# Splitting the convolutions of a fused conditional FFN kernel into two parts on TensorE

**Trace summary.** One profiled execution on the slowest core, in us unless ns is written; L12 is line 12 of the kernel. 1 busy time (PEld: TensorE's weight loads), 2 busy tenths in 40 slices (PEclk: granted clock), 3 DMA queues, 4 the chain that ended last, 5 costly groups with the idle time before them and its releaser, 6 DMA issues.

```text
span 124.1 us, 4305 instructions
## 1 busy us (share of the span) xinstructions
PE 112.1 (90%) x1754; PEld 77.7 (63%) x1754; DVE 74.1 (60%) x185; ACT 43.1 (35%) x85; POOL 68.9 (56%) x99
## 2 busy tenths in 40 slices
PE   4988999996998990999999999999999997799990
PEld 1256749652755660776768767777777684587880
DVE  6262858406965880098739847981987378166441
ACT  0423129239267401532264044407322622430210
POOL 6930048963964785018844880776188308966540
PEclk9997568599999999999999999999999999999998
DMA  1998899799676999829386650504223152022023
GB/s 40 216 202 237 238 217 190 189 221 234 162 170 185 239 230 276 164 96 248 106 238 185 157 168 9 174 25 147 86 90 129 46 169 84 0 84 84 28 101 130
DMA packets 11508, 18.60 MB, mean 150 GB/s; under 512 B 1754, under 2 KB 2906, under 8 KB 11490
## 3 DMA queue, kind: packets, MB, share of 16 engines
q1 hardware_dynamic: 10800, 18.17, 56.0%
q10 hardware_dynamic: 498, 0.12, 0.5%
q0 software_dynamic: 192, 0.05, 0.3%
HBM read 14.12 MB, written 4.19 MB: 148 GB/s over the span
## 4 chain that ended last, share of the span: by engine, by line
PE 33%; issue 26%; POOL 24%; DVE 5%; ACT 2%; POOLq 1%; DVEq 0%
PE ps L359 11%; POOL x L876 9%; POOL z_lo L882 9%; POOL rounded L863 6%; PE ps L402 3%; PE ps L387 3%; PE ps L394 3%; PE ps L405 3%; PE ps L336 2%; PE ps L319 1%; DVE delta L633 1%; PE ps L379 1%; PE ps L311 1%; DVE c_scale L617 1%; PE ps L448 1%
## 5 line engine op out<-in xcount | busy, mean ns | idle before, releaser
L876 POOL TENSOR_TENSOR x<-xr,delta 128x512 f32<-128x512 f32 x16 | 18.6, 1165 | 31.1 <-DVE delta L633 28.3
L359 PE MATMUL ps<-xs,conv_st 32*32 32x256 f32 x1280 | 31.2, 428 | 3.1 <-issue 3.1
L359 PEld LDWEIGHTS ps<-xs,conv_st 32*32 32x32 f32 x1280 | 18.9, 108 | 10.4 <-issue 4.4
L882 POOL TENSOR_TENSOR z_lo<-z,z_hi 128x512 fp32r<-128x512 f32 x16 | 20.4, 1276 | 4.8 <-ACT z_hi L774 3.7
L603 DVE TENSOR_REDUCE row_max<-ysb 128x2 f32<-128x512 f32 x16 | 10.8, 681 | 18.4 <-ACT ysb L762 18.3
L774 ACT ACTIVATE z_hi<-z 128x512 fp32r<-128x512 f32 x16 | 10.1, 631 | 32.4 <-DVE z L641 32.3
L762 ACT ACTIVATE ysb<-ps,bias_col 128x256 f32<-128x256 f32 x32 | 13.3, 479 | 15.1 <-PE ps L359 15.1
L394 PEld LDWEIGHTS ps<-mix,x 128*128 128x128 f32 x128 | 16.6, 191 | 2.8 <-POOL x L876 0.6
L402 PE MATMUL ps<-sign,z_hi 128*128 128x512 f32 x60 | 17.6, 415 | 0.4 <-ACT aggb_bc L755 0.4
L387 PE MATMUL ps<-wq,xq 128*128 128x512 f16 x64 | 16.6, 381 | 1.5 <-DVE delta L633 1.2
L394 PE MATMUL ps<-mix,x 128*128 128x128 f32 x128 | 17.1, 276 | 0.1
(11 more groups left out here) (106 smaller groups left out, 97.1 us busy)
## 6 DMA issues: line engine op xcount, KB each, us to landing
xs<-in_x_dram SPq DMA_DIRECT2D x32, 256.0 KB, 5.2
xr<-in_x_dram SPq DMA_DIRECT2D x16, 256.0 KB, 4.2
out_dram<-res SPq DMA_DIRECT2D x15, 256.0 KB, 2.1
q_raw<-in_L_ffn_weight_dram SPq DMA_DIRECT2D x4, 256.0 KB, 3.2
sign_raw<-in_L_ffn_kernel_dram SPq DMA_DIRECT2D x1, 256.0 KB
out_dram<-res SPq DMA_DIRECT2D x2, 128.0 KB, 1.8
w_sb<-in_L_cond_W_dram SPq DMA_DIRECT2D x1, 64.0 KB, 1.8
w_sb<-in_L_cond_W_dram ACTq DMA_DIRECT2D x1, 64.0 KB, 3.8
```

The source lines that it names most:

```text
L359: mm = pe.matmul(Y[r][C * j:C * (j + 1), HL * qs[0]:HL * (qs[-1] + 1)], conv_st[C * r:C * (r + 1), m].rearrange("k o p -> k (o p)"), xs[C ...
L876: nc.gpsimd.tensor_tensor(x1[:, t % NX1, :], xr[:, t % 4, :], delta[:, t % 2, :], ALU.add)\
L882: nc.gpsimd.tensor_tensor(z_lo[:, t % NH, :], z[:, t % 2, :], z_hi[:, t % NH, :].bitcast(F32), ALU.subtract)\
```

**Timings so far.**

| What | Value |
|---|---|
| time, median of 2 runs | 126.16 us (124.84 to 127.49) |
| the profiled execution's own time | 126.21 us |
| its span in the profile | 124.1 us |
| PE busy (share of the span) | 112.1 us (90%) |
| PEld, DVE, ACT, POOL busy | 77.7, 74.1, 43.1, 68.9 us |
| PE busy between 55 and 95 us | 40.00 of 40 us, granted clock 1.00 |
| PE busy between 45 and 55 us | 6.94 of 10 us |
| PE busy between 105 and 110 us | 3.87 of 5 us |
| granted clock, 10 to 15, 15 to 20, 20 to 25 us | 0.56, 0.76, 0.66 |

**Task.**

```python
# layer 0
y    = grouped_conv1d(x, weight, taps=9, pad=4, groups=4) + (c @ c_weight.T)[:, :, None] + bias
a    = max(abs(y), axis=-1) / 127           # one scale per row of y
acc  = round(y / a) @ round(w / w_scale).T  # int8 values, exact sums
x    = x + float16(acc * a * w_scale)
# layer 1
h    = gelu(gelu(cond @ W0 + b0) @ W1 + b1)
att  = softmax(h @ W2 + b2)                 # 8 experts
z    = einsum(einsum(att, mix_weight), x) + (att @ bias_k)
x    = x + scale * (z @ (2 * kernel - 1))
```

**Change tried.** The loop's convolutions for t = 6, 8, 10, 12 and 14 are cut: steps 0 and 1 stay at the head of the iteration, and steps 2 to 4 follow the turn of t-2 and the ffn1 product of t-5, ahead of ffn0 of t-2. The semaphore that says that the convolution is done is raised by step 4, as before. At the start, the order on TensorE and VectorE changes: steps of the first two convolutions, the logits, ffn0 of tile 0 and some copies move, and there is one more warming matmul. Near the end, VectorE scales the product of tile 12 ahead of computing the scales of tiles 14 and 15, and GpSimd rounds tile 14 and tile 15 one by one, each behind a sum. ScalarE's program is not touched.

```diff
@@ -53,7 +53,7 @@
     NX = 2
     NX1 = 6
     NH = 3
-    WARM = (11, 2, 1)
+    WARM = (11, 2, 2)
     assert D == P and CH * SH == C and NR == 4 and MS * SH == TAPS + 1 and NT == 16 and NQ == 4
 
     x_rows = x.rearrange("b c l -> (b c) l")
@@ -362,12 +362,6 @@
                                        start=(m == 0), stop=(m == MS - 1), tile_position=(C * r, C * j))
                 return mm
 
-            def conv(n, qs):
-                conv_inputs(n, qs)
-                for m in range(MS):
-                    mm = conv_step(n, qs, m)
-                mm.then_inc(conv_done, 1)
-
             def turn_tile(t):
                 pe.wait_ge(quant_done, t + 1)
                 need(pe, xq_ready, t)
@@ -439,6 +433,11 @@
             warm(WARM[1], Y[0])
             hidden2()
             warm(WARM[2], Y[0])
+            pe.wait_ge(conv_copied, 2 * SH)
+            conv_inputs(0, [0])
+            conv_step(0, [0], 0)
+            logits()
+            conv_step(0, [0], 1)
             pe.wait_ge(cond_copied, 3)
             pe.wait_ge(fside_copied, 2)
             for g in range(2):
@@ -448,13 +447,10 @@
                 mm = pe.matmul(FIN[:, B * g:B * (g + 1)], fside_rep[:, g].rearrange("a j o p -> a (j o p)"),
                                ones[0:1, 0:B], start=False, stop=True)
             mm.then_inc(ctx_ready, 1)
-            logits()
-            pe.wait_ge(conv_copied, 2 * SH)
-            conv_inputs(0, [0])
-            for m in range(MS - 1):
-                conv_step(0, [0], m)
+            conv_step(0, [0], 2)
+            conv_step(0, [0], 3)
             attention()
-            conv_step(0, [0], MS - 1).then_inc(conv_done, 1)
+            conv_step(0, [0], 4).then_inc(conv_done, 1)
             mixing_bias()
             pe.wait_ge(bias_copied, NB)
             mixing_weights(range(0, 4))
@@ -464,17 +460,17 @@
             mixing_weights(range(4, OH))
             ffn0_weights(2)
             ffn0_weights(3)
-            ffn0_scales()
             conv_inputs(0, [1])
             conv_step(0, [1], 0)
+            conv_step(0, [1], 1)
+            ffn0_scales()
             pe.wait_ge(wq_ready, LC)
             turn_tile(0)
-            conv_step(0, [1], 1)
             conv_step(0, [1], 2)
+            ffn0_tile(0)
             turn_tile(1)
             conv_step(0, [1], 3)
             conv_step(0, [1], 4).then_inc(conv_done, 1)
-            ffn0_tile(0)
             ffn0_tile(1)
             pe.wait_ge(wsc_ready, 1)
             spread_bias(0)
@@ -483,7 +479,11 @@
             pe.wait_ge(agg_spread, 2 * NB)
             for t in range(4, NT + 5):
                 if t % 2 == 0 and t < NT:
-                    conv(t // 4, [t // 2 % 2])
+                    conv_inputs(t // 4, [t // 2 % 2])
+                    for m in range(MS if t == 4 else 2):
+                        mm = conv_step(t // 4, [t // 2 % 2], m)
+                    if t == 4:
+                        mm.then_inc(conv_done, 1)
                 if t == 4:
                     spread_bias(1)
                     mix_tile(0)
@@ -498,6 +498,10 @@
                     ffn1_tile(t - 5)
                 if t - 5 == NT - 1:
                     ffn1_last(t - 5)
+                if t % 2 == 0 and 4 < t < NT:
+                    for m in range(2, MS):
+                        mm = conv_step(t // 4, [t // 2 % 2], m)
+                    mm.then_inc(conv_done, 1)
                 if 2 <= t - 2 < NT:
                     ffn0_tile(t - 2)
                 if 1 <= t - 3 < NT:
@@ -672,12 +676,12 @@
                .then_inc(low_high_ready, 1)
             dve.wait_ge(low_high_ready, 1)
             softmax_first()
-            conv_bias()
             softmax_second()
             ffn0_maximum(0)
+            conv_bias()
+            attention_copy()
             ffn0_maximum(1)
             ffn0_inverses(0)
-            attention_copy()
             ffn0_maximum(2)
             ffn0_maximum(3)
             ffn0_inverses(1)
@@ -705,10 +709,10 @@
                     result(t - 5)
                 if t % 2 == 0 and t < NT:
                     maxima(t + 1)
+                if 2 <= t - 2 < NT:
+                    dequantise(t - 2)
                 if t == NT - 2:
                     scales(t, 2)
-                if 2 <= t - 2 < NT:
-                    dequantise(t - 2)
             result_half(NT - 1, 0)
             result_half(NT - 1, 1)
 
@@ -907,11 +911,13 @@
             for t in range(4, NT + 5):
                 if 0 <= t - 4 < NT:
                     low_part(t - 4)
-                if t % 2 == 1 and t < NT:
+                if t % 2 == 1 and t < NT - 1:
                     quantise(t - 1)
                     quantise(t)
                 if 2 <= t - 2 < NT:
                     first_sum(t - 2)
+                if t in (NT - 2, NT - 1):
+                    quantise(t)
 
 
 # ---- launch: one core; inputs and outputs as the reference has them ----
```

**Estimate beforehand.** The prediction took TensorE to bound the kernel in the loop, where the change could only add waits. It summed 126.2 + 5.8 - 1.9 - 0.6 to about 129.4 us and said 129.2 us, range 126.2 to 131.6 us.

**After the run.** Change in run time: +7.0%.

The kernel became slower: 133.95 us median (133.76 to 138.24, 11 runs) against 126.76 us before (124.84 to 128.62, 10 runs), a ratio of 1.070 with a 95% interval of 1.063 to 1.077.

A forecast was written before the change was run, and what follows sets the result against it.

The forecast's parts named there:

- the loop: Five split convolutions: ffn0 waits about 1.15 us for xq behind each convolution's end, costing about 5.8 us.
- the end: Last tiles: waits for the rounded tiles (1.13 us), delta and the sum go, giving back about 1.9 us in all.
- the start: ffn0 of tile 0 moves up and a 0.99 us delta wait goes, but mix copies come no earlier: 0 to 0.6 us gained.
- The side: Whole kernel: slower by over 2% at chance 0.55, within 2% at 0.35, faster by over 2% at 0.10.
- the stall near 46 us: TensorE's 3 us stall was left as it is; the strongest opposing case had it shrink, giving about 125 us.
- The later rounding just fits: In the loop, rounding needs some 8 us from the convolution's end to the next turn, and was claimed to just fit.

**Why the prediction was wrong.**

The forecast was 129.2 us with a range up to 131.6 us, from 126.2 us + 5.8 (the loop) - 1.9 (the end) - 0.6 (the start); these terms add up to 129.5 us, not to the 129.4 us that was written. The side was right, and the loss was more than twice the forecast one: 133.95 us against 126.76 us.

The main cause of the slowdown is the place of the convolution's second part: directly ahead of the quantised product (ffn0), with the turn and the last product (ffn1) moved in front of it. ScalarE copies out the first piece of the new convolution ahead of the turned tile (xq) that ffn0 needs, and this order was left as it was, so ffn0 waits about 1.15 us behind the convolution in each of five pairs. With the split alone in the kernel of before, the time was 132.66 us (5.6% more) and a tile pair took 13.05 us instead of 11.33 us. With the same cut but ffn1 left behind the second part, a pair took 11.66 us and no such wait was left. VectorE has an order of the same kind (the maxima of the new convolution ahead of the result that frees ffn1's place), which shows once ScalarE's is mended. With the split kept and both orders changed (on ScalarE the copy of the turned tile ahead of the convolution's first piece, on VectorE the result ahead of the maxima), a pair took 11.96 us and the kernel 127.01 us. The changed kernel as a whole with both orders mended was not run.

The step that failed is the size of the loop's term: the wait of ffn0 was taken for all that the split costs, 5.8 us. With the split alone the stretch from the first split convolution to the end lost 8.9 us, the stall near 46 us left out. The two terms of the start and the end were wrong as well, and one error, the stall, went the other way.

Point by point:

- **TensorE bounds the loop, so the change can only add waits there.** Right: in the pair after, TensorE was busy 11.87 of 13.07 us where it had been busy all of 11.33 us. But not all of the loss is idle time: its busy time grew by 0.54 us.
- **ffn0 waits about 1.15 us for ScalarE in each of five pairs, 5.8 us.** The wait is right in mechanism and size: five waits of 1.14 to 1.17 us. As the loop's whole loss it is too small, and this is the step that failed. A pair grew by 1.74 us. Of the other 0.6 us, about 0.3 us is the cut itself (0.33 us a pair with the cut and nothing else), and 0.28 us is ffn1 in the even iteration: it started 0.48 us after the turn's start instead of 0.20 us, and the result before it, which frees its place, ended only at 65.70 us behind the scales. With both orders changed the trace names this wait, 0.15 to 0.19 us. Before, the convolution's whole length had lain over it. With the split alone the loss was 1.2 us in the first pair, 5.2 us in the next three, and 2.5 us from the last loop convolution's start to the end.
- **Taking that wait away would give the 1.15 us back.** This follows from a sum that has no other loss in the loop, and it is not so: with ScalarE's order changed alone a pair came down by 0.61 us, as ffn1 then started 0.50 us later (0.32 us of it listed as a wait) for the result behind VectorE's maxima. Here the next wait in line took about half of what the first one gave up.
- **The later rounding just fits.** Right: rounding began at 64.10 us and the turn's matmuls ran at 65.37 us right behind the convolution's first part, with no wait.
- **The end gives back 1.9 us.** Mis-sized: the end's order by itself gave 0.9 us by the time, and it gave the same in the changed kernel, where the last stretch took 32.8 us against 33.65 us with the split alone. The waits that the prediction shows, 1.13 us for the rounded tile and 0.18 us for delta, went, as foreseen, but the mixing product then waited 0.87 us for VectorE's bias addition behind the scales, and 1.6 us in the changed kernel.
- **The start gives 0 to 0.6 us, and the stall near 46 us stays.** Both wrong, and it is luck that they nearly cancel. With the new start alone the convolution of tiles 4 and 5 came 2.6 us later: the first convolution step, moved up, waited 1.8 us for its input, and the copies into mix began at 32.38 us instead of 29.61 us, as they stand on ScalarE behind the copies of the second convolution, which ended later. Part of this lies in a lower granted clock (0.66 against 0.74 from 10 to 30 us); how much was not separated. But the stall of 3.1 us was gone too, and the time was 1.006 times that of before (0.999 to 1.013). The split alone also made the stall go.

Sum by what was measured, on the spans of the traces: 124.1 + 8.9 (the split) - 0.9 (the end) + 2.6 (the start) - 3.1 (the stall) = 131.6 us, against spans of 131.7 to 131.9 us in the seven shortest of the changed kernel's 14 executions. How the 0.3 us of a cut divides into its parts, and why the stall comes and goes, stays open.

**What to carry to other kernels.**

Before moving work on one in-order engine, list for each other engine which of its instructions stands ahead of the one that is wanted next, and what that instruction waits for; a piece moved later pulls everything queued behind its consumers later too (xq in the loop, the copies into mix at the start). An engine's order has to be moved along with the work, on every engine that consumes both: here two such edits gave back about two thirds of what the split cost in a pair (13.05 to 11.96 us). Where the bounding engine is busy all the time, as TensorE was for 40 of 40 us of this loop, a reorder that takes no work out has nothing to win there, and a gain or loss at the start has to be followed to where it may be taken back by a stall.

**What the runs showed of the hardware.**

A convolution of 32x32 matmuls that is interrupted by one turn (full 128x128 weights) took 0.33 us a pair more than an uninterrupted one (11.66 against 11.33 us), with no wait listed. The Trainium skill, TensorEngine Tiling (Array Packing), section Key Properties, says that changing the tiling mode drains TensorE. The 0.33 us for one more change to 128x128 and back fits that; that the change of mode, or a drain, is what costs was not measured by itself.

TensorE's stall "issue" of 3.06 us near 46 us lies in the middle of a convolution, at a matmul with no wait of its own. In the one trace of each kernel it was 2.8 us with the new end, 1.4 us with the split and its two orders, 0.3 us with the cut around the turn, and absent with the new start, with the split alone, and after. In the four traces that have it, it stands at the same place of TensorE's program: 93 or 94 matmuls behind the start of the convolution of tiles 6 and 7. With the split alone TensorE came to this place at about 48.8 us, later than in those four (46.1 to 47.5 us), and did not stall. In before, a 0.02 MB transfer of the instruction queue lies between 46 and 47 us, while the engines that move data are nearly always busy (0.9 or more of most slices from 40 to 52 us); such a transfer lies between 45 and 47 us with the split alone too, so it doesn't make the stall by itself. The Trainium skill, Runtime: NRT & Kernel Launch, section Instruction fetch mechanics, has instructions refilled in 16 KiB blocks by the sequencer's own DMA queue, with a cost mostly hidden. A block's size agrees with the 14 transfers and 0.23 MB of that queue; that the stall is a late block was not tested and stays open.

From 10 to 30 us the granted clock was 0.50 in the profiled executions of after and of after with ScalarE's order changed, 0.66 with the new start alone and 0.74 to 0.91 in the kernels with the old start, though TensorE was busy about 19 us or more of the 20 in all of them. Of its two levels (1.2 and 2.4 GHz) it held the lower one all through the first two. Why is open.
